# Edge expansions of a graph network: granule numbers by products instead of loaded rows, one-hots a chunk ahead

## What was changed

The table is no longer stored to DRAM and no longer loaded row by row. `plan_targets` picks, by four matrix products, the bounds and the steps of all 660 columns at once; the steps are split into three bf16 parts. In layer 2, each column of `found` is now a comparison on VectorE (99 partitions x 128) and a product of it with the three step parts on TensorE; a reduction adds the three parts. In both layers the one-hot of chunk c + 1 is made before the copies or sums of chunk c.

```diff
 def plan_targets(nc, m):
+            dve.wait_ge(s["known"], 16)
+            link(v.tensor_copy(rest, known.bitcast(I32)))
+            v.tensor_scalar(picks, rest, m.lane_no[0:BUCKETS, :], None, ALU.is_equal).then_inc(s["picked"], 1)
+            dve.wait_ge(s["chosen"], 4)
+            dve.wait_ge(s["numbers"], 2)
+            for n in range(2):
+                cols = slice(n * half, (n + 1) * half)
+                link(v.tensor_tensor(m.group_ends[0:BUCKETS, cols], m.psum[n][0:BUCKETS, 0:half], base[0:BUCKETS, cols], ALU.subtract))
+                link(v.tensor_copy(steps_of(0)[:, cols], m.psum[2 + n][0:BUCKETS, 0:half]))
+                link(v.tensor_tensor(rest[:, cols], m.psum[2 + n][0:BUCKETS, 0:half], steps_of(0)[:, cols], ALU.subtract))
+                link(v.tensor_copy(steps_of(1)[:, cols], rest[:, cols]))
+                link(v.tensor_tensor(steps_of(2)[:, cols], rest[:, cols], steps_of(1)[:, cols], ALU.subtract))
...
+            pe.wait_ge(s["picked"], 1)
+            for n in range(4):
+                nc.tensor.matmul(m.psum[n][0:BUCKETS, 0:half], table[:, n // 2 * SPARE:n // 2 * SPARE + BUCKETS],
+                                 picks[:, n % 2 * half:(n % 2 + 1) * half], start=True, stop=True).then_inc(s["chosen"], 1)
...
-            sp.wait_ge(s["stored"], 1)
-            sp.dma_start(m.targets, table).then_inc(s["back"], 16)
...
+            sp.dma_start(known.bitcast(I32), m.target_rows_dram[0, 0:AIMED].partition_broadcast(BUCKETS)).then_inc(s["known"], 16)
 def expand_by_source(nc, m, layer):
-            def rows(n, c):
-                numbers = bounded_values(nc, ENG.SP, m.target_block[:, bass.ds(n * SET, SET)], NB)
-                for e in range(SET):
-                    sp.dma_start(m.target_rows[:, c % 2 * SET + e, :], m.targets[bass.ds(numbers[e], 1), :].rearrange("a f -> (a f)")
-                                 .partition_broadcast(P)).then_inc(rows_in[c % 2], 16)
...
-            def find(i, c):
+            def reach(i, c):
                 n = i * chunks + c
-                dve.wait_ge(rows_in[c % 2], i * (chunks // 2 * 16 * SET) + c // 2 * (16 * SET) + 16 * SET)
+                dve.wait_ge(s["expanded"], n * 4 + 4)
                 for e in range(SET):
-                    row = m.target_rows[:, c % 2 * SET + e, :]
-                    dve.wait_ge(s["found"], n * SET + e + 1)
-                    v.scalar_tensor_tensor(m.junk[:, e % 2, 0:BUCKETS], row[:, 0:BUCKETS], m.granule_no[:, bass.ds(n * SET + e, 1)],
-                                           row[:, SPARE:SPARE + BUCKETS], ALU.is_le, ALU.mult,
-                                           accum_out=m.found[:, bass.ds(n * SET + e, 1)]).then_inc(s["found"], 1)
+                    v.tensor_scalar(m.reached[0:BUCKETS, c % 2, e, :], m.iota_row[0:BUCKETS, :], m.group_ends[0:BUCKETS, bass.ds(n * SET + e, 1)],
+                                    None, ALU.is_ge).then_inc(s["reached"], 1)
+
+            def take(i, c, u):
+                n = i * chunks + c
+                v.tensor_reduce(m.found[:, bass.ds(n * SET + u // 2 * (SET // 2), SET // 2)],
+                                quad[:, 2 * u + 1, FOUND:FOUND + 3 * (SET // 2)].rearrange("p (e n) -> p e n", n=3), AX, ALU.add
+                                ).then_inc(s["taken"], 1)
...
             def body(i, first):
                 for c in range(chunks):
-                    turn(i, c)
+                    if first and c == 0:
+                        turn(i, c)
+
+                    turn(i, c + 1)
                     if layer == 2:
-                        find(i, c)
+                        reach(i, c)
...
+                        if layer == 2 and u % 2:
+                            for e in range(SET // 2):
+                                g = u // 2 * (SET // 2) + e
+                                if e == 0:
+                                    pe.wait_ge(s["reached"], n * SET + g + SET // 2)
+                                done = nc.tensor.matmul(quad[:, 2 * u + 1, FOUND + 3 * e:FOUND + 3 * e + 3],
+                                                        m.reached[0:BUCKETS, c % 2, g, :],
+                                                        m.group_steps[0:BUCKETS, bass.ds(n * SET + g, 1), :].rearrange("p e n -> p (e n)"),
+                                                        start=True, stop=True)
                         done.then_inc(s["expanded"], 1)
```

More of the change, by code:

```diff
@@ L168, in allocate @@
     at += 10 * SB * D
-    m.target_rows = arena[:, at:at + 12 * 2 * SPARE].rearrange("p (g f) -> p g f", g=12)
-    at += 12 * 2 * SPARE
+    m.reached = arena[:, at:at + 12 * P // 2].bitcast(BF16).rearrange("p (c e f) -> p c e f", c=2, e=6)
+    at += 12 * P // 2
     assert at <= ARENA
@@ L222, in allocate @@
     assert free + AIMED <= 4 * TP
+    m.group_ends = m.granule_no
+    m.group_steps = tables[:, at - TD // 2:at - TD // 2 + AIMED * 3 // 2].bitcast(BF16).rearrange("p (k n) -> p k n", n=3)
+    assert AIMED * 3 <= TD
     m.onehot_attr = [part.bitcast(BF16).rearrange("p (f s) -> p f s", s=CB) for part in (attr_onehot, tables[:, free:free + CB * P // 2])]
@@ L279, in allocate @@
     m.lanes_dram = dram("lanes_dram", (TSX * P,), BF16)
-    m.targets = dram("targets", (BUCKETS, 2 * SPARE))
     m.target_rows_dram = dram("target_rows_dram", (3, KD * P), I32)
@@ L1201, in plan_targets @@
     with ExitStack() as ctx:
-        s = sems(nc, "made", "turned", "numbers", "stored", "back", "clear")
+        s = sems(nc, "made", "turned", "numbers", "stored", "back", "clear", "known", "picked", "chosen")
         sb = lambda name, shape, dt=F32: ctx.enter_context(nc.sbuf_tensor(name, shape, dt))
@@ L1211, in plan_targets @@
         first, steps = whole(17), whole(18)
+        wide_at = lambda n: m.both[:, 20 * SPARE + n * AIMED:20 * SPARE + (n + 1) * AIMED]
+        known, picks, rest, base = wide_at(0)[0:BUCKETS, :], wide_at(1)[0:BUCKETS, :], wide_at(2)[0:BUCKETS, :], wide_at(3)
+        steps_of = lambda n: m.group_steps[0:BUCKETS, :, n]
+        half = AIMED // 2
         need, need_f, start = (m.both[0:NB, 16 * SPARE + n:16 * SPARE + n + 1] for n in range(3))
@@ L1301, in _ @@
                            allow_small_or_imprecise_dtypes=True).then_inc(s["numbers"], 1)
-            nc.gpsimd.iota(m.granule_no, pattern=[[P, AIMED]], base=0, channel_multiplier=1,
-                           allow_small_or_imprecise_dtypes=True)
+            nc.gpsimd.iota(base, pattern=[[P, AIMED]], base=0, channel_multiplier=0,
+                           allow_small_or_imprecise_dtypes=True).then_inc(s["numbers"], 1)
         @block.sync
         def _(sp):
-            sp.wait_ge(s["stored"], 1)
-            sp.dma_start(m.targets, table).then_inc(s["back"], 16)
             sp.wait_ge(s["stored"], 2)
@@ L1312, in _ @@
                              allow_slow_non_contiguous=True).then_inc(s["back"], 16)
-            sp.wait_ge(s["back"], 64)
+            sp.wait_ge(s["back"], 48)
+            sp.dma_start(known.bitcast(I32), m.target_rows_dram[0, 0:AIMED].partition_broadcast(BUCKETS)).then_inc(s["known"], 16)
             for r, to in enumerate((m.target_block, m.target_bank, m.target_row)):
                 sp.dma_start(to, m.target_rows_dram[r, :].rearrange("(a k) -> a k", a=1)).then_inc(s["back"], 16)
-            sp.wait_ge(s["back"], 112)
+            sp.wait_ge(s["back"], 96)
 def split_parts(nc, m, with_lanes):
@@ L1386, in expand_by_source @@
     with ExitStack() as ctx:
-        s = sems(nc, "blank", "turned", "expanded", "put_act", "put_dve", "dst", "summed", "added", "row", "found", "zeros")
+        s = sems(nc, "blank", "turned", "expanded", "put_act", "put_dve", "dst", "summed", "added", "row", "reached", "found", "taken", "zeros")
         lanes_in = ring(nc, "lanes_in", 5)
         attr_in = ring(nc, "attr_in", 5)
-        rows_in = ring(nc, "rows_in", 2)
         stored = ring(nc, "stored", 5)
@@ L1400, in expand_by_source @@
         SET = 6
+        FOUND = 2 * PARTS
         def sum_of(u, n):
@@ L1434, in store, with step @@
                              ).then_inc(stored[c % 5], 16)
-            def step(n, c, more, next_rows):
+            def step(n, c, more):
                 if more:
@@ L1440, in step @@
                     lanes(n + 5, c)
+                if more == "all":
                     if layer == 3:
@@ L1444, in step @@
                         attr(n + 5, c)
[L1445 to L1449, removed]
                 store(n, c)
@@ L1456, in _ @@
                     attr(c, c)
-            if layer == 2:
-                for c in range(2):
-                    rows(c, c)
             with sp.Fori(0, BODIES - 1) as i:
                 for c in range(chunks):
-                    step(i * chunks + c, c, True, True)
+                    step(i * chunks + c, c, "all")
             for c in range(chunks):
-                step((BODIES - 1) * chunks + c, c, c < chunks - 5, c < chunks - 2)
```

(14 more changed lines are left out.)

## The program it belongs to

```python
h = jnp.maximum(_layernorm(x, axis=-1), 0.0)
x = x + _L1_gnn_ref(h, W, bias, src, dst, 12500)   # segment_sum((h * deg_out**-.5 @ W)[src], dst) * deg_in**-.5 + bias
h = jnp.maximum(_layernorm(x, axis=-1), 0.0)
x = x + _L2_gnn_ref(h, edge_index, edge_attr, ...) # segment_sum(relu(h[src] + edge_attr), dst), then two products
```

## Where the time went without the edit

| | |
|---|---|
| median of three runs | 10731.88 us |
| profiled execution, own time | 10732.74 us |
| its span in the profile | 10730.9 us |
| VectorE / TensorE / GpSimd busy | 57% / 57% / 47% of the span |
| first expansion (layer 2) | about 3514 to 5232 us of the span |
| second expansion (layer 3) | about 6272 to 7211 us of the span |
| one-hot of a chunk (VectorE, line 1485) | 746 ns, 220 times |
| one column of `found` (VectorE, line 1494) | 322 ns, 660 times |

### Profiler output for the unedited kernel

One profiled execution on the slowest core, in us unless ns is written; L12 is line 12 of the kernel. 1 busy time (PEld: TensorE's weight loads), 2 busy tenths in 40 slices (PEclk: granted clock), 3 DMA queues, 4 the chain that ended last, 5 costly groups with the idle time before them and its releaser, 6 DMA issues. The chain is left out here.

```text
span 10730.9 us, 186075 instructions
## 1 busy us (share of the span) xinstructions
PE 6164.1 (57%) x34202; PEld 4856.2 (45%) x34203; DVE 6114.5 (57%) x21186; ACT 2042.9 (19%) x6369; POOL 5066.7 (47%) x4974
## 2 busy tenths in 40 slices
PE   2677777777566211111366523336664788888886
PEld 2566566666454111110255511125554666666664
DVE  7566666666598322222588776665554444444444
ACT  4222222222212111110011011110001122222222
POOL 0466666666573000000377500008884677777773
PEclk8555555555556555555688755557787555555556
DMA  7544444444364899999877867764456333333333
GB/s 124 138 129 131 129 130 128 128 131 131 100 136 90 123 130 128 129 122 114 164 230 231 188 148 183 182 159 145 142 138 94 99 81 81 79 81 81 81 81 37
DMA packets 1915478, 1361.99 MB, mean 127 GB/s; under 512 B 1273046, under 2 KB 1736665, under 8 KB 1913312
## 3 DMA queue, kind: packets, MB, share of 16 engines
q1 hardware_dynamic: 1672848, 906.60, 40.6%
q0 software_dynamic: 200704, 415.20, 15.1%
q10 hardware_dynamic: 40912, 29.67, 1.6%
HBM read 989.13 MB, written 361.86 MB: 126 GB/s over the span
## 5 line engine op out<-in xcount | busy, mean ns | idle before, releaser
L1845 POOL DMA_INDIRECT arena<-expanded,idx x1152 | 1409.7, 1224 | 1582.9 <-DVE idx L1701 1073.8
L1078 POOL DMA_INDIRECT sorted_edges<-arena,idx x1664 | 1619.3, 973 | 1103.8 <-issue 625.5
L1970 POOL DMA_INDIRECT arena<-node_table,idx x1760 | 1660.8, 944 | 557.0 <-issue 390.7
L1560 PE MATMUL banks<-arena 128*128 x3520 | 657.7, 361 | 2081.6 <-issue 1954.0
L1006 PE MATMUL banks<-arena,onehot 128*128 x3520 | 1173.7, 441 | 652.1 <-DVE onehot L944 615.2
L1560 PEld LDWEIGHTS banks<-arena 128*128 128x128 bf16 x3520 | 366.4, 104 | 2372.7 <-issue 2288.7
L1006 PEld LDWEIGHTS banks<-arena,onehot 128*128 128x128 f32 x3520 | 895.3, 316 | 917.7 <-issue 908.8
L1946 PE MATMUL banks<-arena 128*128 128x64 f32 x3520 | 1215.1, 449 | 0.0
L1941 PE MATMUL banks<-arena 128*64 128x65 f32 x3520 | 843.7, 343 | 402.4 <-ACT arena L1957 401.7
L1946 PEld LDWEIGHTS banks<-arena 128*128 128x128 f32 x3520 | 884.5, 312 | 211.4
L1494 DVE SCALAR_TENSOR_TENSOR junk<-arena,edge_tables 128x99 f32<-128x99 f32 x660 | 212.4, 322 | 1227.1 <-DMA arena<-targets 1134.8
(11 more groups left out here) (397 smaller groups left out, 11574.7 us busy)
## 6 DMA issues: line engine op xcount, KB each, us to landing
arena<-sorted_edges SPq DMA_DIRECT2D x220, 524.0 KB
arena<-lanes_dram SPq DMA_DIRECT2D x220, 512.0 KB, 15.1
expanded<-arena SPq DMA_DIRECT2D x110, 784.0 KB, 15.1
arena<-in_attr_rows SPq DMA_DIRECT2D x576, 130.0 KB
arena<-targets SPq DMA_DIRECT2D x660, 100.0 KB
arena<-sorted_edges SPq DMA_DIRECT2D x110, 536.0 KB, 4.2
arena<-row_keys SPq DMA_DIRECT2D x110, 512.0 KB, 5.0
arena<-sorted_edges SPq DMA_DIRECT2D x110, 512.0 KB, 4.1
```

The source lines that it names most:

```text
L1078: nc.gpsimd.indirect_dma_start(m.sorted, bass.IndirectOffsetOnAxis(ap=m.idx[:, j % (4 * CH):j % (4 * CH) + 1], axis=0), m.out_ring[:, slot ...
L1560: done = nc.tensor.matmul(quad[:, 2 * u + j // 2, j % 2 * PARTS:(j % 2 + 1) * PARTS], m.turned16[:, c % 2, (4 * u + j) * P:(4 * u + j + 1) ...
L1845: nc.gpsimd.indirect_dma_start(to, None, rows, bass.IndirectOffsetOnAxis(ap=m.idx[:, c % aims * groups + g:c % aims * groups + g + 1], axis=0)
L1970: nc.gpsimd.indirect_dma_start(slots[:, j % SLOTS, 0:D], None, m.table, bass.IndirectOffsetOnAxis(ap=m.idx[:, j % SLOTS:j % SLOTS + 1], ax ...
```

## On the chip

Faster: a run takes 11.0% less time than it did.

The changed kernel took 9552.68 us (median of eight runs, 9538.66 to 9558.09), the kernel before 10734.75 us in the same eight rounds: ratio 0.8898, 95% interval [0.8889, 0.8908], or 1182 us less. The forecast was 9750 us with a range from 9640 to 9900, so the change was faster as forecast, but by more than the range allowed.

A forecast was written before the change was run, and what follows sets the result against it. It took the DMA queue, held by target-row loads, to bound the first expansion, and the one-hot in the cycle the second: 10732 - 814 - 187 + 20 = 9751 us, predicted as 9750 us, range 9640 to 9900.

The forecast's parts named there:

- That makes 7.9 us, and with some friction 8.2 us: First expansion: store 5.7 us plus lane load 2.2 us, 8.2 us a chunk with friction, from 15.6; gain 814 us.
- The queue's 0.77 x 8.5 = 6.5 us: Second expansion: DMA queue's limit per chunk once the one-hot is made ahead; chunk taken as 6.8 us, gain 187 us.
- VectorE's own 6.4 us: Second expansion: VectorE's limit per chunk once the one-hot leaves the cycle; chunk taken as 6.8 us, from 8.5.
- Small terms: Planning stage: a broadcast load, four products and a dozen VectorE steps, all serial, estimated to add 20 us.
- The other side: First expansion: stores hold the queue, it stays at 15.6 us a chunk; total about 10,755 us; slower given 0.03.

## Afterwards

### Why the prediction was right in its mechanism and too small in its size

**The main cause of the 1182 us is the removal of the target-row loads, six a chunk, each of which read one row of 800 bytes 128 times.** The first expansion went from 1729.6 to 793.2 us, which is 936 of the 1182. On another chip, where the kernel before takes 10572 instead of 10735 us, the loads were put back into the changed kernel with no engine reading or using the rows: its first expansion took 1617.5 us. With the same number and size of pieces read from separate places it took 983.5 us there, so 634 us come from the common place, and the rest of the way to 793.2 us (some 190 us, from two chips) from carrying these loads at all. With the buffer of the unread rows five chunks deep instead of two the stage still took 1616.4 us, so neither a wait of VectorE nor a loop of landing and reloading was the limit. The forecast said that these loads, and not the stores, held the DMA queue of that stage, and that was right. It did not ask why they were so dear; that it is the common place they read was shown only by the run with spread pieces.

**The second cause is the one-hot made a chunk ahead.** Put alone into the kernel before, it brought 262 us (ratio 0.9752), nearly all of it in the second expansion, where the forecast had placed it. In the first it brings next to nothing while the target rows are loaded, but some of the gain once they are gone: with the loads removed and the one-hot left at the head of its chunk, that stage took 871.7 us, 7.8 us a chunk, against 793.2 us and 6.9 with both (on different chips). With the loads removed alone SyncE, which issues the transfers, waited 5.2 us a chunk for VectorE; in the whole change its waits there come to 23.4 us in some hundred chunks. The forecast gave the first stage's gain to the loads alone and did not see that its floor could be reached only with the one-hot out of the cycle too. That its 7.9 us for the queue lies near these 7.8 us is chance, since the queue was not the limit there.

**The step that failed: "That makes 7.9 us, and with some friction 8.2 us".** I priced a store at the 140 GB/s of a stretch with nothing but stores (5.7 us), a lane load at a rate scaled up to a DMA share of 1 (2.2 us), and added the two and 0.3 us. Measured, the chunk takes 6.9 us, at a share of 1.16 and 187 GB/s. The price of the store held: the changed kernel's last stores, with no load left beside them, move 134 GB/s, or 6.0 us each. It is the lane load that was mis-sized: beside the stores it adds about 1 us (an estimate, 6.9 less 6.0), not 2.2, so a good part of it overlaps with them, and there was no friction to add. That term gave 814 us; it was 936.

**Two limits too long in the second expansion.** "The queue's 0.77 x 8.5 = 6.5 us" took a share of 1 for full, and "VectorE's own 6.4 us" was the cycle of 8.5 less one wait of 2.08, not VectorE's busy time. The stage went to a share of 1.12 and 6.1 us a chunk against my 6.8, with VectorE busy 5.4 us a chunk, so 262 us instead of 187. The row that could have warned me was in the forecast's own evidence: the drain of the stores before the change showed a share of 1.25. The Trainium skill's page DMA: Bandwidth & Descriptors, section "Two DMAs through the same engine are not ordered", says that descriptors of a queue start in order but are pipelined, with separate queues for reading and writing. The traces' shares of 1.12 to 1.26 agree with that: packet times overlap, and their sum passes one.

**Small terms.** Planning cost 14.5 us where I had estimated 20. The sums by target behind the first expansion, whose code is unchanged, came out 13.1 us longer. On the other chips this stretch lay between 1025.3 and 1031.4 us whatever the expansion before it did, so I take it for no part of the change, but that is argued, not shown.

**The other side.** The way to a slower kernel was that the stores, not the target rows, hold the queue. It fell: the stores are unchanged, and the stage takes less than half its time. The two mis-sized terms, 122 and 75 us, make up the distance of 197 us between 9750 and 9553, while the small terms nearly cancel; the range's lower end allowed for only 110 of it.

### What to carry to other kernels

Before pricing a DMA-bound stage by bytes, ask whether its loads read one short row many times: such loads can take several times the queue time of equal bytes read from separate places (here 7.3 us a chunk against 1.7 above the chunk without them, from two chips), and a small matrix product against a table in SBUF can take their place. A mean DMA share is no fraction of a ceiling at 1, and a load beside stores can cost less than its bytes at the rate of a load alone: here about 1 us instead of 2.2. What an engine's cycle takes less one wait is not the engine's own time; its busy time in the stretch is the lower bound. When both a serial cycle and a queue can hold a stage, shortening the lesser one shows only once the greater is gone, so the two steps have to be timed alone and together.

### What the runs showed of the hardware

- 128 reads of one 800-byte row: with six such loads a chunk the stage ran at 137 GB/s and 14.2 us a chunk; with the same pieces spread over 100 KB it ran at 220 GB/s and 8.6 us a chunk on the same chip. That is 5.6 us for 600 KB, or 0.9 us more for each load. A packet of 800 bytes took 93 ns in the mean in the first case and 42 ns in the second. Why that is so, no run here tells. The lane load reads one row 128 times as well, a row of 4 KB, and no run reads it from separate places, so what the length of the row does is open.
- A DMA share well above 1 can be held: 1.16 over 720 us and 1.12 over 620 us in the changed kernel.
- Stores in pieces of 392 bytes, several in the queue and nothing beside them, moved 134 to 140 GB/s; together with loads in pieces of 4 KB the queue moved 187 GB/s.
- While the slow broadcast loads are in the queue the share is lower (0.86 to 0.92), so a share below 1 did not mean that the queue had room.
